# First batch of a gated cross-attention block on Trainium2: loads moved behind the first keys' copies, a second buffer for turned probabilities, two query tiles per instruction

## What was changed

- The order of the first loads: the key weights and the first half of the context come ahead of the query weights. TensorE computes the first keys before it spreads the query weights' largest value over the partitions.
- The load of `wu` (ScalarE's queue) and those of `wo` and of the second batch's `x` (SyncE's queue) wait for the copies of the first keys into `k_blocks`; `wo` also for the second half's keys, since the staging of the keys moves from `wg_lo` to `prob` and `x1`. GpSimd clears `wg_lo` ahead of the steps.
- In the first batch chunk 2 is turned into a second buffer, `pt16_too` (the place of `wu` in `stage_b`), and chunk 3 waits for the weighing of chunk 1 only.
- The reload of the first batch's `x` as residual moves from ScalarE's queue at step 16 to SyncE's, behind the last transpose of probabilities.
- VectorE's reciprocals and low parts and GpSimd's normalisation take two query tiles in one instruction; the steps that follow move by one.
- The last chunk is weighed in halves of two query tiles, with the projection of the first tiles between them.

```diff
...
@@ -131,7 +131,6 @@
         wv_sb = early(wd_hi, (KD, D))
         wk_sb = early(wu_lo, (KD, D))
         ctx_sb = early(wd_lo, (KD, B * CT))
-        k_stage = early(wg_lo, (KD, B * CT))
         k_parts = wu_hi[:, :, :].rearrange("p k n -> p (k n)")[:, 0:2 * KD * B * CT]
         k_parts = k_parts.rearrange("p (n s) -> p n s", n=2 * KD)
@@ -201,6 +200,8 @@
         qa_hi = sb("qa_hi", [P, KD, S], F16)
         qa_lo = sb("qa_lo", [P, KD, S], F16)
         prob = sb("prob", [P, 2, TT, KEYS], F32)
+        k_stage = [t.rearrange("p k n -> p (k n)")[:, 0:KD * HALF * CT].rearrange("p (k n) -> p k n", k=KD)
+                   for t in (prob[:, 0], x1[:, :, :])]
         nmax = sb("nmax", [P, 2, TT, HPC], F32)
         psums = sb("psums", [P, 2, TT, HPC], F32)
         rsums = sb("rsums", [P, 2, TT, HPC], F32)
...
@@ -353,7 +357,9 @@
         def turned_probs(b, c):
-            return pt16_too if c % 2 and not (isinstance(b, int) and b == 0) else pt16
+            if isinstance(b, int) and b == 0:
+                return pt16_too if c == 2 else pt16
+            return pt16_too if c % 2 else pt16
         def wait(eng, semaphore, count):
@@ -436,21 +442,30 @@
                 sp.dma_start(x1[:, t, :], x_v[f + 1, :, t, :]).then_inc(res_loaded[t], 16)
             def first_batch():
-                for n in range(3, FIRST_STEPS + 3):
-                    c, t = (n - 3) // TT, (n - 3) % TT
+                for n in range(4, FIRST_STEPS + 4):
+                    c, t = (n - 4) // TT, (n - 4) % TT
                     if c == 0 and t == 0:
                         sp.wait_ge(pad_set, 1)
                         sp.wait_ge(q_lo_done, KD)
+                    elif t == 0 and c == 1:
+                        sp.wait_ge(pv_done, 1)
+                    elif t == 0 and c == 2:
+                        sp.wait_ge(w_hi_done, HI_ORDER.index(WU) + 1)
+                        sp.wait_ge(w_lo_done, HI_ORDER.index(WU) + 1)
                     elif t == 0:
-
-                        sp.wait_ge(pv_done, c)
+                        sp.wait_ge(pv_done, 2)
                     turn_tile(0, c, t)
-                    if n == 3:
+                    if n == 4:
                         store_values(0)
                         store_values(1)
+                    elif n - 3 in V_STEP:
+                        store_values(V_STEP.index(n - 3))
+                    if n == 5:
                         load_values(0)
-                    elif n - 2 in V_STEP:
-                        store_values(V_STEP.index(n - 2))
+                    if n == 4:
+
+                        sp.wait_ge(k_lo_done, 2)
+                        sp.dma_start(x1[:, :, :], wo.rearrange("(k p) n -> p k n", p=P)).then_inc(wo_loaded, 16)
                     if n == 9:
                         sp.wait_ge(w_hi_done, 3)
                         sp.wait_ge(w_lo_done, 3)
@@ -459,6 +474,9 @@
                         sp.wait_ge(k_stored, 16)
                         load_keys(1)
                         load_mask(1)
+                sp.wait_ge(w_hi_done, HI_ORDER.index(WO) + 1)
+                sp.wait_ge(w_lo_done, HI_ORDER.index(WO) + 1)
+                sp.dma_start(x1[:, :, :], x_v[0]).then_inc(first_res_loaded, 16)
                 turn_layernorm(0, 1)
                 for half in (0, 1):
                     sp.wait_ge(v_stored[half], 16 * 2 * B // 2)
@@ -496,13 +514,14 @@
                     store(b - 1, TT - 1)
             load_x(0)
-            sp.dma_start(pt_sb[:, :, :], wq.rearrange("(k p) n -> p k n", p=P)).then_inc(wq_loaded, 16)
-            for dst, src in ((bq_sb, bq), (bk_sb, bk)):
-                sp.dma_start(dst[:, :], src).then_inc(bias_loaded, 16)
             sp.dma_start(wk_sb, wk.rearrange("(k p) n -> p k n", p=P)).then_inc(wk_loaded, 16)
             for half in (0, 1):
                 cols = slice(HALF * CT * half, HALF * CT * (half + 1))
                 sp.dma_start(ctx_sb[:, :, cols], ctx_t[:, :, cols]).then_inc(ctx_loaded[half], 16)
+                if half == 0:
+                    sp.dma_start(pt_sb[:, :, :], wq.rearrange("(k p) n -> p k n", p=P)).then_inc(wq_loaded, 16)
+                    for dst, src in ((bq_sb, bq), (bk_sb, bk)):
+                        sp.dma_start(dst[:, :], src).then_inc(bias_loaded, 16)
             load_mask(0)
             sp.dma_start(bv_sb[:, :], bv.partition_broadcast(P)).then_inc(small_loaded, 16)
             sp.dma_start(gates[:, 0:1], g_xattn.partition_broadcast(P)).then_inc(small_loaded, 16)
@@ -514,7 +533,7 @@
             for j in range(HPC):
                 part = slice(HD * j, HD * (j + 1))
                 sp.dma_start(k_rows[part, :, CT * j:CT * (j + 1)], k_parts[part, :, 0:CT]).then_inc(k_first, 16)
-            sp.dma_start(x1[:, :, :], wo.rearrange("(k p) n -> p k n", p=P)).then_inc(wo_loaded, 16)
+            sp.wait_ge(k_first, 16 * HPC)
             load_x(1)
             first_batch()
@@ -560,6 +579,14 @@
                 pool.tensor_tensor(rstd[:, 1, t:t + 1], vare[:, 1, t:t + 1], half_neg[:, 0:1],
                                    ALU.pow).then_inc(rstd_done[1], 1)
+            def normalise_two(c, t):
+                two = slice(t, t + 2)
+                pool.wait_ge(rsum_done, TT * c + t + 2)
+                p4 = prob[:, c % 2, two, :].rearrange("p t (h s) -> p (t h) s", h=HPC)
+                r3 = rsums[:, c % 2, two, :].rearrange("p t h -> p (t h)")
+                pool.tensor_tensor(p4, p4, r3.unsqueeze(2).to_broadcast((P, 2 * HPC, CT)),
+                                   ALU.mult).then_inc(prob_done, 2)
+
             def normalise(b, c, t):
                 pool.wait_ge(rsum_done, KD * TT * b + TT * c + t + 1)
                 p3 = prob[:, c % 2, t, :].rearrange("p (h s) -> p h s", h=HPC)
@@ -595,14 +622,12 @@
             def first_batch():
                 for n in range(ALL_STEPS):
-                    if 1 <= n <= FIRST_STEPS:
-                        normalise(0, (n - 1) // TT, (n - 1) % TT)
-                    if n - 1 in V_STEP:
-                        low_values(V_STEP.index(n - 1))
+                    if 2 <= n <= FIRST_STEPS and n % 2 == 0:
+                        normalise_two((n - 2) // TT, (n - 2) % TT)
+                    if n - 2 in V_STEP:
+                        low_values(V_STEP.index(n - 2))
                     for w, half in CLEAR_STEPS.get(n, []):
-                        if w == 0:
-                            pool.wait_ge(k_lo_done, 2)
-                        elif w == 1:
+                        if w == 1:
                             pool.wait_ge(k_done, 2 * KD)
                             pool.wait_ge(amax_done, READY[GROUP_OF[KB]])
                         else:
@@ -645,6 +670,8 @@
                 layernorm_scale2(b, 3)
             layernorm_scale1(0)
+            clear(0, 0)
+            clear(0, 1)
             first_batch()
             with pool.Fori(1, B - 1) as b:
                 slots(b)
@@ -713,6 +740,13 @@
                 act.wait_ge(pv_done, KD * b + c + 1)
                 act.activation(qa_hi[:, c, :], aux[:, :], ACT.Identity, scale=1.0 / P_TOP).then_inc(attn_hi_done, 1)
+            def high_attn_half(r):
+
+                cols = slice(2 * P * r, 2 * P * (r + 1))
+                act.wait_ge(half_weighed if r == 0 else pv_done, 1 if r == 0 else KD)
+                act.activation(qa_hi[:, KD - 1, cols], aux[:, cols], ACT.Identity,
+                               scale=1.0 / P_TOP).then_inc(half_hi_done if r == 0 else attn_hi_done, 1)
+
             def tanh_gate(f, m):
                 act.wait_ge(gate_done, MH * f + m + 1)
...
@@ -769,10 +802,14 @@
                         exps(0, n // TT, n % TT)
                     if 2 <= n < FIRST_STEPS + 2:
                         high_probs(0, (n - 2) // TT, (n - 2) % TT)
-                    if n - 1 in WEIGH_STEP:
-                        high_attn(0, WEIGH_STEP.index(n - 1))
-                    if n - 1 in V_STEP:
-                        high_values(V_STEP.index(n - 1))
+                    if n - 2 in WEIGH_STEP[:KD - 1]:
+                        high_attn(0, WEIGH_STEP.index(n - 2))
+                    if n == 18:
+                        high_layernorm(0, 1)
+                    if n in (19, 20):
+                        high_attn_half(n - 19)
+                    if n - 2 in V_STEP:
+                        high_values(V_STEP.index(n - 2))
                     if n == 0:
                         copy_keys(1, 1)
                     if n == 1:
@@ -790,18 +827,12 @@
                         act.wait_ge(w_lo_done, 2)
                         act.dma_start(stage_a[:, :].rearrange("p (m n) -> p m n", m=MH),
                                       wd_t.rearrange("(m p) n -> p m n", p=P)).then_inc(wd_loaded, 16)
-                    if n in (14, 15):
+                    if n == 14:
                         act.wait_ge(shift_done, 2)
-                        for t in (2 * (n - 14), 2 * (n - 14) + 1):
+                        for t in range(TT):
```

(132 more changed lines are left out.)

## The program it belongs to

```python
xn = layernorm(x)                                   # x: (8, 512, 512)
q, k, v = xn @ Wq + bq, ctx @ Wk + bk, ctx @ Wv + bv   # ctx: (8, 77, 512)
p = softmax(where(mask == 0, -1e9, q @ k.T / sqrt(32)))  # by head: (512, 77)
x = x + tanh(g_xattn) * ((p @ v) @ Wo + bo)
h = silu(layernorm(x) @ wg.T) * (layernorm(x) @ wu.T)    # wg, wu: (1536, 512) / 127
out = x + tanh(g_ffn) * (h @ wd.T)
```

## Baseline

| | before |
|---|---|
| median of 3 runs | 869.46 us |
| profiled execution, its own time | 867.9 us |
| its span in the profile | 866.1 us |
| mean granted TensorE clock | 0.968 |
| TensorE busy (matmuls) | 787.1 us, 91% |
| VectorE busy | 584.7 us, 68% |
| ScalarE busy | 504.8 us, 58% |
| GpSimd busy | 328.1 us, 38% |

### Profiler output for the unedited kernel

One profiled execution on the slowest core, in us unless ns is written; L12 is line 12 of the kernel. 1 busy time (PEld: TensorE's weight loads), 2 busy tenths in 40 slices (PEclk: granted clock), 3 DMA queues, 4 the chain that ended last, 5 costly groups with the idle time before them and its releaser, 6 DMA issues.

```text
span 866.1 us, 14425 instructions
## 1 busy us (share of the span) xinstructions
PE 787.1 (91%) x4244; PEld 351.0 (41%) x4244; DVE 584.7 (68%) x1174; ACT 504.8 (58%) x1542; POOL 328.1 (38%) x363
## 2 busy tenths in 40 slices
PE   3766723999999999999999999999999999999998
PEld 2332200444444444444444444444444444434443
DVE  6548683668677768677777767676777587855431
ACT  3237783499428952797169814993389428951330
POOL 2007354244353444255225442444335342552230
PEclk9889875999999999999999999999999999999999
DMA  8675757424663456344743475246533653553001
GB/s 301 166 249 155 207 114 147 95 63 74 135 144 83 77 113 156 96 93 86 175 108 64 93 169 135 48 89 149 128 82 73 135 138 89 91 110 73 12 1 49
DMA packets 236950, 98.89 MB, mean 114 GB/s; under 512 B 213896, under 2 KB 219640, under 8 KB 236792
## 3 DMA queue, kind: packets, MB, share of 16 engines
q1 hardware_dynamic: 231912, 83.63, 43.3%
q10 hardware_dynamic: 5008, 14.89, 5.2%
HBM read 36.46 MB, written 11.54 MB: 55 GB/s over the span
## 4 chain that ended last, share of the span: by engine, by line
PE 53%; ACT 20%; DVE 10%; issue 6%; DMA 6%; SPq 2%; POOL 1%; DVEq 1%; ACTq 1%; POOLq 0%
PE big L1318 31%; PE big L1500 19%; ACT prob L694 11%; ACT stage_b L720 3%; DMA stage_b<-p 2%; DVE stage_b L1089 2%; ACT p L704 2%; DVE stage_b L1098 2%; PE aux L1426 1%; SPq L406 1%; DVE prob L1061 1%; DMA k_blocks<-wu_hi 1%; ACT stage_a L727 1%; PE big L1346 1%; DMA pt<-in_wq 1%
## 5 line engine op out<-in xcount | busy, mean ns | idle before, releaser
L578 POOL TENSOR_TENSOR stage_a<-stage_b,stage_a 128x512 f16<-128x512 f32 x96 | 111.1, 1157 | 289.3 <-ACT stage_a L727 289.3
L694 ACT ACTIVATE prob<-prob,nmax 128x77 f32<-128x77 f32 x512 | 176.0, 348 | 17.6 <-DVE nmax L1068 17.6
L1318 PE MATMUL big<-xt,wg_hi 128*128 128x512 f16 x768 | 182.0, 380 | 0.0
L1318 PE MATMUL big<-xt,wu_hi 128*128 128x512 f16 x768 | 181.6, 379 | 0.0
L1500 PE MATMUL big<-wd_hi,stage_a 128*128 128x512 f16 x768 | 169.8, 379 | 0.3 <-POOL stage_a L578 0.3
L1089 DVE SCALAR_TENSOR_TENSOR stage_b<-stage_b,big 128x512 f32<-128x512 f32 x96 | 65.7, 684 | 94.1 <-ACT stage_b L720 91.5
L566 POOL TENSOR_TENSOR prob<-prob,rsums 128x308 f32<-128x308 f32 x128 | 94.2, 753 | 76.7 <-DVE rsums L1073 76.7
L1318 PEld LDWEIGHTS big<-xt,wu_hi 128*128 128x128 f16 x768 | 74.0, 98 | 93.3 <-issue 6.0
L1500 PEld LDWEIGHTS big<-wd_hi,stage_a 128*128 128x128 f16 x768 | 73.6, 98 | 94.2 <-issue 5.5
L1318 PEld LDWEIGHTS big<-xt,wg_hi 128*128 128x128 f16 x768 | 70.6, 98 | 84.7
L676 ACT ACTIVATE xn<-xa 128x512 f16<-128x512 f32 x60 | 35.1, 623 | 118.2 <-DVE xa L1016 98.6
(11 more groups left out here) (134 smaller groups left out, 963.9 us busy)
## 6 DMA issues: line engine op xcount, KB each, us to landing
xa<-in_x SPq DMA_DIRECT2D x9, 1024.0 KB, 5.3
out<-x SPq DMA_DIRECT2D x28, 256.0 KB, 2.2
stage_a<-in_wg_t ACTq DMA_DIRECT2D x1, 3072.0 KB, 12.5
stage_b<-in_wu_t ACTq DMA_DIRECT2D x1, 3072.0 KB, 11.0
stage_a<-in_wd_t ACTq DMA_DIRECT2D x1, 3072.0 KB, 12.8
x<-in_x SPq DMA_DIRECT2D x12, 256.0 KB, 2.7
x<-in_x ACTq DMA_DIRECT2D x12, 256.0 KB, 2.7
wd_lo<-in_ctx_t SPq DMA_DIRECT2D x2, 616.0 KB, 10.9
```

What stands on the lines that cost most here:

```text
L578: pool.tensor_tensor(h_lo[:, m, :], hf[:, m % 2, :], h_hi[:, m, :], ALU.subtract).then_inc(h_lo_done, 1)
L694: ins = act.activation(cols, cols, ACT.Exp, bias=nmax[:, c % 2, t, j:j + 1], accum_out=psums[:, c % 2, t, j:j + 1])
L1318: mm = pe.matmul(bank, lhs, rhs, start=(n == 0), stop=(n == len(pairs) - 1))
```

## On the chip

Slower: a run takes 0.56% more time than it did.

The kernel after took 874.04 us (median of 8 runs, 872.13 to 879.29), the kernel before 870.17 us (median of 8, 867.24 to 872.17). The ratio after to before is 1.0056, with a 95% interval of 1.0031 to 1.0080: slower by 0.3 to 0.8%. The profiled execution took 875.62 us, with a span of 873.8 us and a mean granted clock of 0.959.

A forecast was written before the change was run, and what follows sets the result against it. TensorE runs without gaps from 146.5 us, so time cut from the first batch ahead of that shortens the whole. Terms of 6.8 + 4 + 1 - 2, about 10 us, gave 859.5 us, range 853.5 to 866.

The forecast's parts named there:

- a saving of 0.5 us of fixed cost: First batch's softmax steps: instructions over two query tiles save perhaps 0.5 us and give it back as latency.
- The delayed loads: Loads of wu, wo and x held back in the first batch: wanted only some steps later, given no cost.
- strongest way to the other side: Held-back wu, wo and x land late, stall weight splits and, with a late residual, cost over 10 us: 871 us.
- The first keys' copies: Ahead of the first scores: copies land in about 3.5 us instead of 10.28, so 6.5 to 7 us go.
- 4 us for the second buffer and the late reload of x: End of first batch: TensorE's 12.7 us wait for the last turned probabilities shrinks, 4 us gained.
- 1 us for the halves: End of first batch: weighing the last chunk in halves lets the projection start on two tiles, about 1 us gained.
- 2 us for the residual: After the first batch: late residual load shares its queue with the second layernorm's transposes, barely hidden; 2 us subtracted.

## Afterwards

### Why the prediction was wrong

**The main cause.** VectorE and GpSimd taking two query tiles in one instruction made the whole 8 to 16 us slower, and this was priced at nothing. Undoing it alone brought the changed kernel from 874.0 to 858.0 us (ratio to before 0.9868 [0.9822, 0.9914]); putting it alone into the kernel before made that 7.9 us slower (1.0091 [1.0064, 1.0118]). The prediction had taken the pairs for a saving of 0.5 us of fixed cost, given back as latency. This is the step that failed first. The instructions did get cheaper: one low part over two tiles takes 0.78 us, two single ones 2 x 0.45 us; GpSimd's normalisation 1.22 us against 2 x 0.70 (medians). But a pair can begin only when the second tile's exponentials are done, and every engine runs its program in order. The engines' timeline of the kernel after shows one such knot (start us, us, engine, line, operation, in brackets the idle time before and its releaser):

```profile
111.81 0.75 DVE L1085 SCALAR_TENSOR_TENSOR xt<-big,wscale,bv_sb 77x512 f32<-77x512 f32 x1 [2.92 <-PE big L1404]
...
112.48 1.74 DVE L1169 TENSOR_REDUCE amax_q<-stage_a 128x1 f32<-128x1536 int32 x1
...
115.11 0.20 DVE L1113 RECIPROCAL rsums<-psums 128x8 f32<-128x8 f32 x1
...
115.45 1.63 POOL L587 TENSOR_TENSOR prob<-prob,rsums 128x616 f32<-128x616 f32 x1 [9.88 <-DVE rsums L1113]
...
117.12 0.72 ACT L731 ACTIVATE p<-prob 128x616 f16<-128x616 f32 x1 [7.58 <-POOL prob L587]
```

ScalarE had finished the second tile's exponentials at about 109.5 us. VectorE reached the pair's reciprocal only at 115.11 us, behind the copy of a value tile (for which it stood 2.92 us), a maximum over a weight part and a chain of scales, all work of the step before. GpSimd could then normalise, having stood 9.88 us, and ScalarE, which wants the first tile of the pair next, had stood 7.58 us. With single tiles the first tile's reciprocal stands a step earlier in VectorE's program, so it is done before ScalarE asks. ScalarE's stands for the normalisation were 2.4 us in the kernel before, 19.0 us in the changed kernel, 0.3 us in it with single tiles, and 11.3 us in the kernel before with pairs. Reciprocals, normalisation and low parts were paired and undone together, so what each of them costs is open.

The trace of the kernel before could have foretold it. Its small stand of 2.4 us only says that the slack was enough. The slack itself is the time from GpSimd's end on a tile to ScalarE's start on it: 0.0 to 6.8 us over the 16 tiles, 3.1 us in the median, where ScalarE took a tile every 4.4 us. For seven of the eight pairs the first tile had less than one such step to spare, and the pair asks for a step. The tightest one is the tile for which ScalarE stood those 2.4 us:

```profile
86.56 0.69 POOL L566 TENSOR_TENSOR prob<-prob,rsums 128x308 f32<-128x308 f32 x1
...
87.28 0.72 ACT L704 ACTIVATE p<-prob 128x616 f16<-128x616 f32 x1 [2.44 <-POOL prob L566]
```

**The delayed loads.** The prediction gave them no cost, on the ground that they are wanted only some steps later. For wu and the second batch's x that was right: with these and wo held back to about 48 us in the kernel before, and nothing else changed, the whole fell by 9.4 us (0.9892 [0.9862, 0.9921]). For wo it was wrong, because wo was held back further, to 74 us, behind the second half's keys, whose staging the change had moved to wo's place. There it came 0.5 us ahead of a transpose in SyncE's queue and 1.5 us ahead of the keys' store on ScalarE's. The store took 18.3 us instead of 5.7, and ScalarE stood 9.9 us in front of the split of wu. With wo's load put back behind the first keys' copies the changed kernel took 863.0 us, 11 us less; with single tiles as well, 851.4 us. As its strongest way to the other side the prediction had named held-back loads that land late and stall the weight splits. In fact wo's load landed in 8.2 us; what was late was the traffic beside it. (The run with wo's load put back also moved the clearing of `wg_lo` back, which brought the first scores forward by 0.6 us.)

The store and wo's load were issued on different queues, and still the load held the store up. That agrees with the Trainium skill, DMA: Bandwidth & Descriptors, section "Issuing engines are not separate DMA queues": transfers started by different engines end up on the same 16 DMA engines and interleave there. The store landed in 4.5 us when it was issued 2.7 us ahead of wo's load, and in 18.3 us when issued 1.5 us behind it; with wo's load gone from there, but a transpose 1.4 us ahead of the store and wd's load 2.1 us behind, it took 6.3 us. The first suspect, wd's load 2.1 us behind the store, was the wrong one: held back until the store had landed, it left the store at 18.1 us and the whole at 873.8 us (with a longer stand of ScalarE for the store, 14.0 us, that this wait itself brings).

**The first keys' copies.** The prediction said that they land faster once the loads are held back, and that 6.5 to 7 us go. The mechanism was right: 2.6 us to landing, and alone in the kernel before the first scores came 7.7 us earlier. In the changed kernel only 3.6 us of it arrived (first scores at 52.8 us against 56.4), since its first query came 4.6 us later (36.0 us against 31.4). Once the wait for the copies is gone, the scores follow the first query by TensorE's own work: 16.8 us in the changed kernel, 17.4 us in the kernel before with the loads held back, against 25.0 us before. The prediction gave the new front no term. Two things in it are seen in the traces.

First, the change has GpSimd clear `wg_lo` at the start, beside VectorE's scaling of x (before, then the changed kernel):

```profile
11.81 1.90 DVE L1011 TENSOR_SCALAR xa<-xa,mv,rstd 128x512 f32<-128x512 f32 x4
```

```profile
10.53 5.25 POOL L621 MEMSET wg_lo<- 128x3072 f16 x2
...
11.28 6.14 DVE L1046 TENSOR_SCALAR xa<-xa,mv,rstd 128x512 f32<-128x512 f32 x4
```

The same four instructions took 6.14 us instead of 1.90, one of them alone 4.78 us. SyncE's queue shows the turning of the first batch beginning at 20.39 us, where it began at 15.52 us before:

```profile
20.39 11.45 SPq L412 DMA_TRANSPOSE xt<-xn  x4
```

In the run with wo's load put back, where the clearing went back to step 4 too, they took 1.91 us again and the turning began at 16.81 us. But the first query still came at 35.0 us, so this is 1.0 us of the 4.6.

Second, the order of the front. In that run, with no clearing beside it, VectorE took the maximum over wq at 13.75 us instead of 9.55, and then stood for TensorE, which computes the first keys ahead of spreading this maximum:

```profile
20.22 0.56 DVE L932 TENSOR_REDUCE gmax<-sc 128x3 f32<-128x384 f32 x1 [2.92 <-PE sc L1415]
```

The low parts of the last two tiles stand behind that; they were done at 22.7 us, 17.2 us before. That this makes up the other 3.6 us is read from program and traces; the order was not undone by itself, and neither was the clearing.

**The end of the batch.** The prediction took 4 us for the second buffer and the late reload of x, 1 us for the halves, and subtracted 2 us for the residual. From the weighing of chunk 0 to the projection the kernel before took 50.2 us, the changed kernel with single tiles 40.4 us. TensorE's wait for the last turned probabilities, which was to shrink by 4 us, fell from 12.7 to 4.9 us. So this part, with the rest of what moved in the steps, brought about 10 us, twice the 5 us of the two terms; in the changed kernel the pairs took 8 of them back (48.3 us). The parts were not run one by one. The 2 us for the late residual are not seen: from projection to the end of the span it is 719.6 us before and 720.4 us with single tiles, 719.8 us with wo early too.

**The sum.** Gains near those forecast were there, and with pairs and the late wo undone the same change makes 870 into 851 us. Two costs that were set to zero turned a forecast of 10 us faster into 4 to 5 us slower: the pairs, 16 us, or 12 with wo's load already out of the way; and wo's place, 11 us, or 7 with single tiles. That each is less when the other is gone is not clear of the spread of the runs.

### What to carry to other kernels

Where several in-order engines hand tiles round in a ring, an instruction over two tiles saves tenths of a microsecond and costs the slack of one step. Before pairing, read from a timeline how long each tile lies ready before its consumer takes it: the pair's first tile comes a step later, plus whatever the producer's program holds between, and where the slack is less than that, the consumer stands. A small stand of the consumer alone says nothing of how much slack is left. When a load is moved to relieve one transfer, list what is issued within some microseconds of its new place on every queue, and run the hold-back alone first; here it was worth 9.4 us by itself, and the rest of the change hid it.

### What the runs showed of the hardware

DMA engines can be fully busy and move little. Between 146.5 and 148.5 us of the changed kernel, with almost only transposes of probabilities in flight, the DMA share was 1.03 at 198 GB/s. With wo's 1 MB load issued just ahead of chunk 0's second transpose and of the keys' store, and wd's load held away, it was 1.13 at 146 GB/s between 83 and 94 us; with wo out of the way and wd's 3 MB load in flight it was 1.06 at 338 GB/s. The transposes issued in that stretch of the changed kernel (74 to 94 us) took a median of 17.1 us to land, and in the same kernel 3.1 us for the one at 70.86 us, ahead of wo's load. A busy share of the DMA row says nothing without the GB/s beside it.

GpSimd can slow VectorE without any semaphore between them. VectorE's four scalings of 128 x 512 float32 took 5.9 to 6.1 us in the three runs in which GpSimd's clearing of `wg_lo` ran beside them, and 1.9 us in the five in which it did not. GpSimd was not slowed: the clearing took 5.25 us there and 5.24 us where it ran later.
